# Attention blocks spread unevenly over the quarters of a step and turned and met by V singly in turn; the split of queries and keys moved

## The diff under test

The table `QUARTERS` is new: a tile of eight blocks goes (1, 2, 2, 3) instead of (2, 2, 2, 2), one of seven (0, 2, 2, 3) instead of (2, 2, 1, 2), and tiles of two to seven blocks turn none in the first quarter. In the first, third and fourth quarters TensorE turns one block, multiplies one by V, and then does the rest of each; in the first quarter the turned queries and keys, in the fourth the output projection, stand between the first turn and the first product with V. ScalarE splits queries and keys after at most one block, and its high half of oT goes from the first quarter to the third; on VectorE the split stands at the head of the second quarter, which follows the same instructions as before, and in the fourth quarter one low half is made ahead of the normalising and the residual addition and the others behind them, with the reciprocal (third quarter before) in between. What each instruction computes stays.

```diff
-QUARTERS = {1: (0, 1, 0, 0), 2: (0, 1, 1, 0), 3: (1, 1, 1, 0), 4: (1, 1, 1, 1),
-            5: (1, 2, 1, 1), 6: (1, 2, 1, 2), 7: (2, 2, 1, 2), 8: (2, 2, 2, 2)}
+QUARTERS = {1: (0, 1, 0, 0), 2: (0, 0, 0, 2), 3: (0, 1, 0, 2), 4: (0, 2, 0, 2),
+            5: (0, 1, 1, 3), 6: (0, 2, 1, 3), 7: (0, 2, 2, 3), 8: (1, 2, 2, 3)}
...
-        def turning(n, s):
-
-            return n - 1, s
-
-        def used(n, s):
-
-            return ((n - 2, (3,)), (n - 1, ()), (n - 1, (0, 1)), (n - 1, (2,)))[s]
+        def turning(n, s, it):
+
+            m = n - 1
+            return [(m, b, j) for b, j in blocks(m, s)] if real(m, it) else []
+
+        def meeting(n, s, it):
+
+            m, parts = ((n - 2, (3,)), (n - 1, ()), (n - 1, (0, 1)), (n - 1, (2,)))[s]
+            return [(m, b, j) for part in parts for b, j in blocks(m, part)] if real(m, it) else []
 
...
-                def turn(m, part, it):
-                    for b, j in blocks(m, part):
+                def turn(some, it):
+                    for m, b, j in some:
                         if j == 0:
                             pe.wait_ge(exp_done, at(exp_done, m, G, it))
                         if it is not None or b >= 2:
@@ -424,9 +426,9 @@
                                                prob[m % 2][:, h, j * P:(j + 1) * P], c.ident[:, :])
                         ins.then_inc(t_done, 1)
 
-                def values(m, part, it):
-                    V, last = vv[group(m) % 2], tile(m)
-                    for b, j in blocks(m, part):
+                def values(some, it):
+                    for m, b, j in some:
+                        V, last = vv[group(m) % 2], tile(m)
                         if j == 0:
                             pe.wait_ge(rope_done, at(rope_done, m, 1, it))
                             if real(m - 1, it):
@@ -439,22 +441,39 @@
                                   start=False, stop=j == last).then_inc(pv_done, 1)
 
                 def step(n, it):
-                    for s in range(4):
-                        if real(n, it):
-                            scores(n, s, it)
-                        if s == 0 and real(n + 1, it):
-                            turn_qk(n, it)
-                        if s == 2 and real(n + 3, it):
-                            project(n, it)
-                        if s == 3 and (real(n - 4, it) or real(n - 3, it)):
-                            output(n, it)
-                        m, part = turning(n, s)
-                        if real(m, it):
-                            turn(m, part, it)
-                        m, parts = used(n, s)
-                        if real(m, it):
-                            for part in parts:
-                                values(m, part, it)
+                    some, met = turning(n, 0, it), meeting(n, 0, it)
+                    if real(n, it):
+                        scores(n, 0, it)
+                    turn(some[:1], it)
+                    if real(n + 1, it):
+                        turn_qk(n, it)
+                    values(met[:1], it)
+                    turn(some[1:], it)
+                    values(met[1:], it)
+
+                    if real(n, it):
+                        scores(n, 1, it)
+                    turn(turning(n, 1, it), it)
+
+                    some, met = turning(n, 2, it), meeting(n, 2, it)
+                    if real(n, it):
+                        scores(n, 2, it)
+                    if real(n + 3, it):
+                        project(n, it)
+                    turn(some[:1], it)
+                    values(met[:1], it)
+                    turn(some[1:], it)
+                    values(met[1:], it)
+
+                    some, met = turning(n, 3, it), meeting(n, 3, it)
+                    if real(n, it):
+                        scores(n, 3, it)
+                    turn(some[:1], it)
+                    if real(n - 4, it) or real(n - 3, it):
+                        output(n, it)
+                    values(met[:1], it)
+                    turn(some[1:], it)
+                    values(met[1:], it)
                 spans(pe, step)
...
+                def high_parts(some, it):
+                    for m, b, j in some:
+                        a.wait_ge(t_done, at_block(t_done, b, it))
+                        if it is not None or b >= RING:
+                            a.wait_ge(pv_done, at_block(pv_done, b - RING, it))
+                        a.activation(pT_hi[:, b % RING, :], pt[b % 2], ACT.Copy).then_inc(hi_done, 1)
+
...
-                    for s in range(4):
-                        if s == 0 and real(n - 4, it):
-                            m = n - 4
-                            a.wait_ge(norm_done, at(norm_done, m, 1, it))
-                            a.activation(oT_parts[0][:, :], oT[:, :], ACT.Copy).then_inc(ohi_done, 1)
...
+                    some = turning(n, 0, it)
+                    high_parts(some[:1], it)
+                    if real(n + 1, it):
+                        qk_high(n + 1, it)
+                    if real(n, it):
+                        exponential(n, 0, it)
+                    high_parts(some[1:], it)
+
+                    high_parts(turning(n, 1, it), it)
+                    if real(n - 2, it):
+                        take_out(n - 2, it)
+                    if real(n, it):
+                        exponential(n, 1, it)
+
+                    if real(n - 4, it):
+                        m = n - 4
+                        a.wait_ge(norm_done, at(norm_done, m, 1, it))
+                        a.activation(oT_parts[0][:, :], oT[:, :], ACT.Copy).then_inc(ohi_done, 1)
+                    if real(n + 3, it):
+                        m = n + 3
+                        a.wait_ge(proj_done, at(proj_done, m, 1, it))
+                        if real(m - 2, it):
+                            a.wait_ge(rope_done, at(rope_done, m - 2, 1, it))
+                        a.activation(raw[m % 2][:, :], shared[:, 0:GW], ACT.Copy).then_inc(raw_done, 1)
+                    high_parts(turning(n, 2, it), it)
+                    if real(n, it):
+                        exponential(n, 2, it)
+
+                    some = turning(n, 3, it)
+                    high_parts(some[:1], it)
+                    if real(n, it):
+                        exponential(n, 3, it)
+                    high_parts(some[1:], it)
...
+                def low_parts(some, it):
+                    for m, b, j in some:
+                        v.wait_ge(hi_done, at_block(hi_done, b, it))
+                        v.tensor_tensor(pT_lo[:, b % RING, :], pt[b % 2], pT_hi[:, b % RING, :].bitcast(F32),
+                                        ALU.subtract).then_inc(lo_done, 1)
+
                 def step(n, it):
-                    for s in range(4):
-                        if real(n, it):
-                            maximum(n, s, it)
-                        if s == 3 and real(n - 3, it):
-                            m = n - 3
-                            v.wait_ge(rc_done, at(rc_done, m, 1, it))
-                            v.wait_ge(pack_done, at(pack_done, m, 1, it))
-                            if real(m - 1, it):
-                                v.wait_ge(olo_done, at(olo_done, m - 1, 1, it))
-                            v.tensor_tensor(oT[:, :], rec_ps, packed[m % 2][:, :, :].rearrange("p j n -> p (j n)"),
-                                            ALU.mult).then_inc(norm_done, 1)
-                        if s == 3 and real(n - 4, it):
-                            m = n - 4
-                            v.wait_ge(op_done, at(op_done, m, 1, it))
-                            v.tensor_tensor(acc[:, tile(m), :], acc[:, tile(m), :], op_ps, ALU.add).then_inc(add_done, 1)
-                        m, part = turning(n, s)
-                        if real(m, it):
-                            for b, j in blocks(m, part):
-                                v.wait_ge(hi_done, at_block(hi_done, b, it))
-                                v.tensor_tensor(pT_lo[:, b % RING, :], pt[b % 2], pT_hi[:, b % RING, :].bitcast(F32),
-                                                ALU.subtract).then_inc(lo_done, 1)
-                        if s == 0 and real(n + 1, it):
-                            split_qk(n + 1, it)
-                        if s == 2 and real(n - 1, it):
-                            m = n - 1
-                            v.wait_ge(exp_done, at(exp_done, m, G, it))
-                            v.reciprocal(rec[:, m % 4, :], sums[:, m % 2, :]).then_inc(rec_done, 1)
+                    if real(n, it):
+                        maximum(n, 0, it)
+                    low_parts(turning(n, 0, it), it)
+
+                    if real(n + 1, it):
+                        split_qk(n + 1, it)
+                    if real(n, it):
+                        maximum(n, 1, it)
+                    low_parts(turning(n, 1, it), it)
+
+                    if real(n, it):
+                        maximum(n, 2, it)
```

(71 more changed lines are left out.)

## The program it belongs to

```python
attn = jnp.einsum('bkgqd,bkld->bkgql', qh, kh) * SCALE
attn = jnp.where(causal[None, None, None], attn, -jnp.inf)
p = jax.nn.softmax(attn, axis=-1)
out = jnp.einsum('bkgql,bkld->bkgqd', p, vh)
out = out.reshape(B, HQ, L, HD).transpose(0, 2, 1, 3).reshape(B, L, HQ * HD)
return out @ Wo.T
```

## Baseline

| what | value |
|---|---|
| median of 3 runs (lowest to highest) | 3112.47 us (3096.34 to 3117.96) |
| the profiled execution: its time, its span | 3106.89 us, 3105.1 us |
| busy over the span: PE, PEld, DVE, ACT, POOL | 2737.6, 2249.5, 2088.6, 1825.7, 1370.4 us |
| granted TensorE clock, mean | 0.93 |
| busy in 500 to 750 us (inside attention): PE, DVE, ACT | 232.36, 187.57, 191.64 of 250 us |
| granted clock there | 1.00 |

### One profiled run, no edit

How to read it: one execution, slowest core, us unless ns; L and a number is a source line. 1 busy time by engine, 2 the same in 40 slices (tenths; PEclk the granted TensorE clock), 3 DMA queues, 4 the chain that set the end, 5 groups by cost and what they waited for, 6 DMA issues and landing times. The chain is left out here.

```text
span 3105.1 us, 53815 instructions
## 1 busy us (share of the span) xinstructions
PE 2737.6 (88%) x16338; PEld 2249.5 (72%) x16338; DVE 2088.6 (67%) x3886; ACT 1825.7 (59%) x4085; POOL 1370.4 (44%) x2173
## 2 busy tenths in 40 slices
PE   6699869999999879987999999986999999987998
PEld 3466557777777668876777777765777777766887
DVE  4544557777777656675777777765777777765666
ACT  3222157777777633336777777765777777763333
POOL 1455455555555221215555555525555555521121
PEclk9666779999999979997999999997999999997999
DMA  1000011111111111100111111111111111111110
GB/s 49 1 1 0 12 26 33 37 35 36 36 35 28 24 52 50 51 26 23 37 34 37 33 36 35 28 24 35 37 37 34 37 34 37 28 25 51 51 51 24
DMA packets 126827, 100.94 MB, mean 33 GB/s; under 512 B 14304, under 2 KB 115552, under 8 KB 126560
## 3 DMA queue, kind: packets, MB, share of 16 engines
q1 hardware_dynamic: 126560, 97.68, 12.3%
HBM read 46.25 MB, written 1.05 MB: 15 GB/s over the span
## 5 line engine op out<-in xcount | busy, mean ns | idle before, releaser
L559 DVE TENSOR_TENSOR pT_lo<-banks,pT_hi 128x512 fp32r<-128x512 f32 x864 | 572.8, 686 | 275.1 <-ACT pT_hi L484 273.5
L484 ACT ACTIVATE pT_hi<-banks 128x512 fp32r<-128x512 f32 x864 | 493.1, 599 | 345.8 <-PE banks L423 343.4
L523 DVE TENSOR_REDUCE nmax<-banks 128x1 f32<-128x768 f32 (+7 forms) x768 | 577.1, 752 | 134.9 <-PE banks L357 123.9
L355 PE MATMUL banks<-kT,qT 128*128 128x512 f32 (+3 forms) x2304 | 569.3, 356 | 73.9 <-ACT prob L505 72.0
L505 ACT ACTIVATE prob<-banks,nmax 128x768 f32<-128x768 f32 (+7 forms) x768 | 570.9, 743 | 85.3 <-DVE nmax L523 84.9
L423 PE MATMUL banks<-ident,prob 128*128 128x128 f32 x3456 | 505.0, 277 | 56.9 <-DVE pT_lo L559 43.3
L355 PEld LDWEIGHTS banks<-kT,qT 128*128 128x128 f32 x2304 | 413.3, 190 | 188.6 <-ACT prob L505 103.0
L608 POOL TENSOR_TENSOR rope_a<-qkv_raw,rope 128x320 f32<-128x320 f32 x192 | 168.7, 879 | 701.0 <-ACT qkv_raw L477 701.0
L423 PEld LDWEIGHTS banks<-ident,prob 128*128 128x128 f32 x3456 | 386.1, 141 | 105.8 <-DVE pT_lo L559 68.6
L435 PE MATMUL banks<-pT_hi,v 128*128 128x512 f32 x864 | 378.0, 438 | 0.0
L438 PE MATMUL banks<-pT_lo,v 128*128 128x512 f32 x864 | 341.0, 395 | 0.7 <-DVE pT_lo L559 0.7
(11 more groups left out here) (193 smaller groups left out, 5912.6 us busy)
## 6 DMA issues: line engine op xcount, KB each, us to landing
o_main<-o_all SPq DMA_DIRECT2D x384, 64.0 KB, 2.0
o_rest<-o_all SPq DMA_DIRECT2D x384, 64.0 KB, 2.0
w_raw<-in_experts SPq DMA_DIRECT2D x32, 768.0 KB, 4.2
wqkv_raw<-in_ffn_wqkv SPq DMA_DIRECT2D x16, 384.0 KB, 3.1
wo_raw<-in_ffn_wo SPq DMA_DIRECT2D x16, 256.0 KB, 2.7
wqkv_raw<-in_attn_wqkv SPq DMA_DIRECT2D x8, 384.0 KB, 3.0
wo_raw<-in_attn_wo SPq DMA_DIRECT2D x8, 256.0 KB, 2.9
mb_w_in<-in_w_in SPq DMA_DIRECT2D x1, 1344.0 KB, 7.6
```

The lines of the kernel that those rows point to most:

```text
L355: pe.matmul(s_ps[:, lo:hi], qT[n % 2][:, h // 2, h % 2, :], kT[par][:, part, lo:hi], start=part == 0, stop=part == 1 and hi < width)
L484: a.activation(pT_hi[:, b % RING, :], pt[b % 2], ACT.Copy).then_inc(hi_done, 1)
L523: v.tensor_reduce(nmax[:, h:h + 1], s_of(h)[:, 0:(tile(n) + 1) * P], AX.X, ALU.max, negate=True).then_inc(max_done, 1)
L559: v.tensor_tensor(pT_lo[:, b % RING, :], pt[b % 2], pT_hi[:, b % RING, :].bitcast(F32), ALU.subtract).then_inc(lo_done, 1)
```

## Forecast, written ahead of the run

TensorE was taken to set the pace, with only its idle time to win back: half of 130.8 us, 65 us, less 25 to 35 us for alternations, net about 37 us, gives 3075 us, range 3025 to 3125.

## On the chip

Run time went down by 4.1%.

| | before | changed |
|---|---|---|
| median of four runs each (lowest to highest) | 3114.66 us (3096.34 to 3117.96) | 2988.23 us (2968.89 to 2993.18) |
| ratio, 95% interval | | 0.9594 (0.9537 to 0.9651) |
| the profiled execution: its time, its span | 3106.89, 3105.1 us | 2987.84, 2986.1 us |
| the three attention calls, from their first to their last matmul, summed from the trace | 2046.8 us | 1924.8 us |

What follows compares the result with a forecast made beforehand.

Steps and rivals of the forecast that it cites:

- the size of what could be won: TensorE in the attention calls: half of 130.8 us idle before scores and turns counted as won, 65 us.
- the stock: TensorE's idle time before matmuls: 73.9 us in front of the scores and 56.9 us in front of the turns.
- a price for alternation: TensorE, 96 steps with five or more blocks: two more alternations each, about 0.09 us each way, cost 25 to 35 us.
- The first exponential: ScalarE, first quarter: it comes up to 1.0 us earlier (0.42 + 0.60), so the scores' waits for it mostly go.
- The turns' waits: First quarters, two banks: fewer blocks and products with V between turns give VectorE time; 43.3 us waited on low halves.
- the way to the other side: Last quarter: three blocks over two banks make TensorE wait 0.7 us in 96 steps, about 3145 us; slower 0.17.

## Review

### Why the prediction had the right sign and less than a third of the gain

The prediction was 3075 us with 3025 to 3125; the kernel takes 2988.23 us. It forecast about 37 us of gain, and 126 us came; the time lies below the range.

**The main cause.** The gain comes from the uneven table and a matching order of three engines in the fourth quarter, and from neither alone. With the table alone in the kernel before the time was 3150.98 us (1.0116 of before); with the new orders and the even table 3138.91 us (1.0067); together 2988.23 us (0.9594). The table moves turns out of the first two quarters into the fourth. Before, the turns waited 43.3 us for low halves, 40.9 us of it in the second quarter, and the scores 72.0 us for the exponential; now it is 5.4 us (none in the second quarter) and 26.6 us. In the fourth quarter three blocks go through two banks, and TensorE finds a bank free only because it turns one block and then does the output projection and a product with V, while ScalarE makes one high half ahead of the exponential and VectorE one low half ahead of the normalising. With TensorE's order put back in all quarters the time was 3183.67 us (1.0235 of before), with the fourth quarter's orders of both other engines put back 3112.36 us (1.0009), with VectorE's alone 3065.02 us (0.9892) and with ScalarE's alone 3010.57 us (0.9711). The alternation in the third quarter counts for nothing: without it 2985.29 us (0.9601).

**The step that failed: the size of what could be won.** The prediction took the idle time in front of TensorE's scores and turns, 130.8 us, as the stock and half of it, 65 us, as won. That idle time fell by 72.4 us, so the share was nearly right; the stock was not. The idle time in front of the weight loads of the same two groups was 294.4 us and fell by 118.6 us, against 119.0 us of the span. Not all of that stock was there to be won: 98 us of it lay in gaps of at most 0.15 us, and 91 us lie in such gaps after the change too. Matmul busy time fell by 38.2 us with the same 16338 matmuls: a wait covered by the modelled end of the matmul before it shows no gap there and counts as busy, and in front of the weight loads it is seen. One such place in the kernel before, a turn behind the turned queries and keys, which are shown as ending at 1677.98:

```profile
1677.46 0.52 PE L389 MATMUL banks<-ident,qk 128*128 128x128 f32 x3
...
1677.99 0.86 PEld L423 LDWEIGHTS banks<-ident,prob 128*128 128x128 f32 x8 [0.25 <-ACT prob L505]
1677.99 1.09 PE L423 MATMUL banks<-ident,prob 128*128 128x128 f32 x8
```

The weight load has waited 0.25 us for the exponential, and the matmul row shows no wait at all. The Trainium skill, "Perfetto Trace Analysis", section "Identifying the Most-Contended Engine", says that the matmul busy share is no good measure of how near a kernel is to the most TensorE can do, and names the busy share of weight loads as one to use instead; this case agrees, as matmuls were at 88% and weight loads at 72% before (90% and 75% after), and the busy time of the same work changed by 38.2 us for matmuls and by 1.3 us for weight loads.

**The second step that failed: a price for alternation.** The prediction charged 25 to 35 us because the first product after a turn is shown with 0.48 us instead of 0.39. By the starts of the matmuls in the changed kernel's trace (medians) there is hardly such a price. Between two of a block's four matmuls of turning pass 109 ns; from the last of them to the product with the high half 28 ns, and from there to the product with the low half 316 ns, where behind another product it is 233 ns. So 28 + 316 = 344 ns stand against 109 + 233 = 342 ns. From a product to a turn it is 235 ns, the same as from product to product. The longer duration shown for this one matmul was no longer slot. Taken together, the won idle time, put at 65 us, was about 119 us, and the charge was about nothing.

**The first exponential.** The prediction said that it would come up to 1.0 us earlier, 0.42 us of it by moving oT's high half and 0.60 us by turning less in the first quarter, and that the scores' wait would mostly go. The wait went as said, from 72.0 to 26.6 us. In the 24 steps with four key blocks after one with three, the first exponential comes 2.03 us (median) after the step's first scores instead of 2.93 us. But the copy's share was wrong there: with the new table alone it is 2.02 us already, and with oT's copy put back 2.03 us. In one of these steps of the changed kernel ScalarE waits 0.68 us for the turned queries and keys ahead of the split, which is longer than the copy. With that copy put back the time was 2997.60 us, 0.9614 of before against 0.9594, with overlapping intervals.

**The turns' waits and the way to the other side.** The prediction named three blocks over two banks, with the exponential between their copies, as the danger, some 0.7 us in 96 steps and 3145 us. Without the new orders the turns do wait: with the table alone 97.4 us in 99 places, all in the fourth quarter, and that though no exponential stands between the copies in that order; that the time, 3150.98 us, is near 3145 is chance, as the 3145 holds a charge for an alternation that this kernel does not have. The prediction credited the relief to fewer blocks in the first quarters and to the products between turns, and did not count VectorE's new order in the fourth quarter, which it had before it in the diff; ScalarE's it took as a danger only. Both are gains, and needed as TensorE's is. In the changed kernel VectorE makes the low half of the first block ahead of the normalising, and the turns wait 5.4 us for low halves in all. With VectorE's order put back the normalising comes first, and they wait 75.9 us: in one fourth quarter of that run the high half was ready at 1660.43 us, the normalising started at 1660.76 us after 0.82 us of waiting for the turned reciprocals, and the low half only at 1661.51 us. The Trainium skill, "Perfetto Trace Analysis", section "Tensor Engine Instruction (MATMUL, LD_WEIGHTS)", calls ScalarE and VectorE strictly first in, first out; the run with VectorE's order put back agrees, as its low half, though its input is ready, starts behind a normalising that waits 118.8 us in all for the turned reciprocals.

VectorE's order put back cost 2.98 points of the ratio, ScalarE's 1.17 and both together 4.15, their sum; each ratio is against the kernel before as measured beside that run (3097.80 us beside the first two, 3109.21 us beside the third), so the times in us of these runs do not add up as the ratios do. What stays open: TensorE's new order in the first quarter, and the reciprocal's move behind the addition (0.17 us each time), were not put back alone.

### What to carry to other kernels

Where TensorE feeds two banks that two other engines empty in turn, a new distribution of the work and the orders of all three engines are one change: judge them together, since each alone may be slower than the start, as here (1.0116 and 1.0067). In each engine's order, look for a short instruction that frees a bank and stands behind one that waits for something later; that is the one to move up. To size what such a change can win on TensorE, read the idle time in front of the weight loads and not only the gaps between matmuls.

### What the hardware showed that was not expected

Alternating float32 turns (four of 128x128) with 512-column products on TensorE cost next to nothing: 344 against 342 ns over the change to products and 235 against 235 ns back. Waiting was hidden inside matmul busy time: 38.2 us of the 119.0 us won were shown as busy before.
